# Last mixture of experts: weights stationary and 512 tokens moving, expert weights spread by loads and multiplied by GpSimd

## The edit

The loops are turned round. The stage now takes the tokens in 8 groups of 512 and the inner units in 24 blocks of 128. The weights are stationary, the transposed tokens move 512 at a time, and the hidden values come out with inner units on partitions, as the down product needs them, so that they are not transposed. The token's expert weight now varies along the free dimension: the table of weights is transposed, stored in DRAM (`wd`), and each block loads its two experts' rows spread over the partitions (`wb`). GpSimd multiplies silu(gate) by it, VectorE multiplies by up. The result comes out transposed in two banks, is turned back on TensorE, and is added to the residual, which was kept in DRAM (`kept_x`) and is loaded again, because its place in SBUF serves as scratch. The stage is written out instead of looped.

```diff
-    def load_and_split(self, nc, env, a, grouped):
+    def load_and_split(self, nc, env, a, grouped, on_sync):
...
                 @block.sync
                 def _(sp):
                     sp.dma_start(rn[:], a["L3_ffn_router_w"]).then_inc(r_loaded, 16)
+                    on_sync(sp)
                     sp.wait_ge(grouped.done, grouped.total)
                     for k, (kind, g) in enumerate(pieces):
                         if k >= self.SLOTS:
@@ -3289,50 +3290,386 @@
 def layer3_moe(nc, env, a, grouped, out):
 
...
+    Q4 = 4
+    TOK = Q4 * P
+    GROUPS = NT // Q4
+    ov = out.rearrange("(n b) s d -> (b s) n d", b=P // S)
+    kept_x = nc.dram_tensor("l3_kept_x", [P, NT, D], F32).ap()
+    wd = nc.dram_tensor("l3_token_weights", [E, T], F32).ap()
+    x_saved = [env.sem(f"l3_x_saved{q}") for q in range(GROUPS)]
+
+    def save_x(sp, q):
+        tiles = slice(Q4 * q, Q4 * q + Q4)
+        sp.dma_start(kept_x[:, tiles, :], env.x[:, tiles, :]).then_inc(x_saved[q], 16)
+
     with Stage(env, "l3e") as st:
         w = Layer3Weights(nc, st)
-        w.load_and_split(nc, env, a, grouped)
-
...
-        token_moe(nc, env, "l3f", w.G, w.W, E, load, route1, route_act, route2, gated=True, mult=mult, split=True,
-                  out=out.rearrange("(n b) s d -> (b s) n d", b=P // S))
+        w.load_and_split(nc, env, a, grouped, lambda sp: save_x(sp, 0))
+        UNITS = E * w.I // P
+        N = GROUPS * UNITS
+        PARTS = ((0, 0), (0, 1), (1, 0))
+
+        with Stage(env, "l3f") as sf:
+            HL = 1
+            xt = [[sf.sb(f"xt{u}{i}", [P, Q4, DC, P], F32R) for i in range(2)] for u in range(2)]
+            hh = [sf.sb(f"hh{u}", [P, TOK], F32R) for u in range(2)]
+            hl = [sf.sb(f"hl{u}", [P, TOK], F32R) for u in range(HL)]
+            wb = [sf.sb(f"wb{u}", [P, TOK]) for u in range(2)]
...
+            wts = xr[0:E].rearrange("e k d -> e (k d)")
...
+            ps_g = [sf.ps(f"ps_g{u}", [P, TOK]) for u in range(2)]
+            ps_u = [sf.ps(f"ps_u{u}", [P, TOK]) for u in range(2)]
+            ps_y = [sf.ps(f"ps_y{u}", [P, TOK]) for u in range(DC)]
+            ps_x = sf.ps("ps_x", [P, TOK])
+            ps_l = sf.ps("ps_l", [P, TOK])
...
+            def x_part(q, c, part):
+                return xt[q % 2][part][:, :, c, :]
+
+            def rows_of(q, d):
+                return flat(env.x[:, Q4 * q:Q4 * q + Q4, :])[:, d * TOK:(d + 1) * TOK]
+
+            def h(n):
+                return rows_of(n // UNITS, n % 2)
...
+                    def load_weights_of(n):
+                        q, j = divmod(n, UNITS)
+                        if j == 0:
+                            sp.wait_ge(w_stored, 16 * q + 16)
+                        if n >= 2:
+                            sp.wait_ge(m_done, n - 1)
+                        e = P * j // w.I
+                        cut = (e + 1) * w.I - P * j
+                        toks = slice(TOK * q, TOK * q + TOK)
+                        sp.dma_start(wb[n % 2][0:cut], wd[e:e + 1, toks].to_broadcast([cut, TOK])).then_inc(wb_loaded[n % 2], 16)
+                        sp.dma_start(wb[n % 2][cut:P], wd[e + 1:e + 2, toks].to_broadcast([P - cut, TOK])).then_inc(wb_loaded[n % 2], 16)
+
+                    def store_weights(q):
+                        sp.wait_ge(w_taken, q + 1)
+                        sp.dma_start(wd[:, TOK * q:TOK * q + TOK], wts).then_inc(w_stored, 16)
+
+                    def load_x(q, half):
+                        first = Q4 * q + 2 * half
+                        if half == 0:
+                            sp.wait_ge(w_stored, 16 * min(q + 2, GROUPS))
...
+                        sp.wait_ge(x_saved[q], 16)
...
+                        sp.wait_ge(y_added, 2 * q + half + 1)
...
+                    store_weights(0)
+                    for n in range(N):
+                        q, j = divmod(n, UNITS)
+                        load_weights_of(n)
+                        if n == 1:
+                            for k in range(1, GROUPS):
+                                save_x(sp, k)
+                        if q and j == 0:
+                            load_x(q - 1, 0)
+                        if q and j == 6:
+                            store_out(q - 1, 0)
+                            load_x(q - 1, 1)
+                        if q and j == 16:
+                            store_out(q - 1, 1)
+                        if j == 22 and q + 1 < GROUPS:
+                            store_weights(q + 1)
+                    for half in range(2):
+                        load_x(GROUPS - 1, half)
+                        store_out(GROUPS - 1, half)
+                    sp.wait_ge(stored, 16 * 2 * GROUPS)
+
...
+                    def turn_w(q):
+                        pe.wait_ge(w_ready, q + 1)
+                        for k in range(Q4):
...
+                        q, j = divmod(n, UNITS)
+                        factors = [(c, i, m) for c in range(DC) for i, m in PARTS]
+                        for m, (c, i, part) in enumerate(factors):
+                            ins = nc.tensor.matmul(bank[n % 2][:].rearrange("p (k n) -> p k n", k=Q4), parts[part][:, c, j * P:(j + 1) * P],
+                                                   x_part(q, c, i), start=(m == 0), stop=(m == len(factors) - 1))
+                        ins.then_inc(ready, 1)
...
+                    def gate(n):
...
+                    def up(n):
+                        if n >= 2:
+                            pe.wait_ge(h_done, n - 1)
...
+                        pe.wait_ge(lo_ready, n + 1)
+                        if q and j == 0:
...
+                        for d in range(DC):
+                            for m, (i, part) in enumerate(PARTS):
+                                right = hl[n % HL][:] if i else hh[n % 2][:]
+                                ins = nc.tensor.matmul(ps_y[d][:], w.down_parts[part][:, j, d * P:(d + 1) * P], right,
+                                                       start=(j == 0 and m == 0), stop=(j == UNITS - 1 and m == len(PARTS) - 1))
+                        ins.then_inc(dn_done, 1)
+
...
+                            for d in range(DC):
+                                toks = slice((2 * half + k) * P, (2 * half + k + 1) * P)
+                                ins = nc.tensor.transpose(ps_x[:, k * D + d * P:k * D + (d + 1) * P], rows_of(q, d)[:, toks], env.ident[:])
+                        ins.then_inc(y_turned, 1)
...
+                    for k in range(Q4):
+                        turn_x(0, k)
+                        if k:
+                            logits(0, k - 1)
+                    logits(0, Q4 - 1)
+                    for n in range(N):
+                        q, j = divmod(n, UNITS)
+                        gate(n)
+                        up(n)
+                        if n >= 1:
+                            down(n - 1)
+                        if n == 0:
+                            turn_w(0)
+                        if q and j in (3, 13):
+                            turn_y(q - 1, j // 13)
+                        if q + 1 < GROUPS:
+                            if j in (5, 7, 9, 11):
+                                turn_x(q + 1, (j - 5) // 2)
+                            if j in (6, 8, 10, 12):
+                                logits(q + 1, (j - 6) // 2)
+                            if j == 20:
+                                turn_w(q + 1)
...
+                    def silu(n):
+                        act.wait_ge(g_ready, n + 1)
+                        if n >= 2:
+                            act.wait_ge(lo_ready, n - 1)
+                        nc.scalar.activation(h(n), ps_g[n % 2][:], ACT.Silu).then_inc(sg_ready, 1)
+
+                    def high(n):
+                        act.wait_ge(h_done, n + 1)
+                        if n >= 2:
+                            act.wait_ge(dn_done, n - 1)
+                        nc.scalar.activation(hh[n % 2][:], h(n), ACT.Copy).then_inc(hi_ready, 1)
...
+                    for n in range(N):
+                        q, j = divmod(n, UNITS)
+                        silu(n)
+                        high(n)
...
+                @block.gpsimd
+                def _(pool):
+                    prepare(pool, env)
+                    for n in range(N):
+                        pool.wait_ge(wb_loaded[n % 2], 32 * (n // 2) + 32)
+                        pool.wait_ge(sg_ready, n + 1)
+                        nc.gpsimd.tensor_tensor(h(n), h(n), wb[n % 2][:], ALU.mult).then_inc(m_done, 1)
...
+                @block.vector
+                def _(vec):
...
+                    def product(n):
+                        vec.wait_ge(u_ready, n + 1)
+                        vec.wait_ge(m_done, n + 1)
+                        nc.vector.tensor_tensor(h(n), h(n), ps_u[n % 2][:], ALU.mult).then_inc(h_done, 1)
+
+                    def low(n):
+                        vec.wait_ge(hi_ready, n + 1)
+                        if n >= HL:
+                            vec.wait_ge(dn_done, n - HL + 1)
```

(240 more changed lines are left out.)

## The computation

```python
def _L3_ffn_ref(hidden_states, router_w, w_gate, w_up, w_down):
    x = hidden_states.reshape(-1, Hd)          # 4096 x 256, after a layer norm
    logits = x @ router_w.T                    # 32 experts
    probs = jax.nn.softmax(logits.astype(jnp.float32), axis=-1)
    rw, sel = jax.lax.top_k(probs, 8)
    rw = rw / jnp.sum(rw, axis=-1, keepdims=True)
    def body(acc, operand):
        e, wg, wu, wd = operand
        w_e = jnp.sum(jnp.where(sel == e, rw, jnp.zeros_like(rw)), axis=-1)
        h = jax.nn.silu(x @ wg) * (x @ wu)
        return (acc + h @ wd * w_e[:, None], None)
...
x = x + _L3_ffn_ref(_layernorm(x, axis=-1), L3_ffn_router_w, L3_ffn_w_gate, L3_ffn_w_up, L3_ffn_w_down)
```

## The kernel as it stood

| what | value |
|---|---|
| median of 3 runs | 3580.45 us |
| profiled execution | 3580.95 us, span 3579.2 us |
| TensorE matmuls (PE) busy over the span | 2930.8 us (82%) |
| weight loads (PEld), VectorE (DVE), ScalarE (ACT), GpSimd (POOL) | 2203.1, 2082.2, 1470.1, 672.8 us |
| weights of the last mixture loaded and split, first normalized tile | VectorE from 2645.61 us on |
| last mixture, 3000 to 3200 us: PE, PEld, DVE, ACT, POOL busy | 200.00, 198.12, 106.47, 71.79, 0.00 us, granted clock 1.00 |
| last down product of TensorE begins | 3572.46 us |

### One profiled run, no edit

One profiled execution on the slowest core, in us unless ns is written; L12 is line 12 of the kernel. 1 busy time (PEld: TensorE's weight loads), 2 busy tenths in 40 slices (PEclk: granted clock), 3 DMA queues, 4 the chain that ended last, 5 costly groups with the idle time before them and its releaser, 6 DMA issues. The chain is left out here.

```text
span 3579.2 us, 73284 instructions
## 1 busy us (share of the span) xinstructions
PE 2930.8 (82%) x23331; PEld 2203.1 (62%) x23363; DVE 2082.2 (58%) x4917; ACT 1470.1 (41%) x3335; POOL 672.8 (19%) x674
## 2 busy tenths in 40 slices
PE   1999999996886674599956659859549999999999
PEld 0344444444765332467644548748349999999999
DVE  7899999973643677521355511364655555555554
ACT  0677777784222332223323316414143333333332
POOL 3122222100011665030310150354500000000000
PEclk9999999998998898599977579979879999999999
DMA  6133333315111100311230024322030000000000
GB/s 187 37 103 104 104 104 104 103 44 169 29 26 32 27 21 7 109 58 62 67 126 1 19 93 145 115 82 73 2 106 1 6 6 6 6 0 6 6 6 7
DMA packets 220434, 206.73 MB, mean 58 GB/s; under 512 B 44227, under 2 KB 200544, under 8 KB 220278
## 3 DMA queue, kind: packets, MB, share of 16 engines
q1 hardware_dynamic: 211062, 179.57, 16.8%
q0 software_dynamic: 9216, 25.12, 2.1%
HBM read 130.17 MB, written 79.04 MB: 58 GB/s over the span
## 5 line engine op out<-in xcount | busy, mean ns | idle before, releaser
L683 DVE TENSOR_REDUCE l0a_mx<-l0a_ps_a 128x4 f32<-128x1024 f32 x512 | 597.0, 1216 | 58.8 <-PE l0a_ps_a L559 52.3
L648 ACT ACTIVATE l0a_pr<-l0a_ps_e 128x512 f32<-128x512 f32 x1024 | 534.3, 600 | 116.3 <-PE l0a_ps_e L570 116.1
L3332 DVE SCALAR_TENSOR_TENSOR l3f_sg<-l3f_sg,l3f_wt,l3f_ps_u 128x96 f32<-128x96 f32 x1024 | 253.0, 309 | 305.5 <-ACT l3f_sg L924 305.5
L924 ACT ACTIVATE l3f_sg<-l3f_ps_g 128x384 f32<-128x384 f32 x256 | 125.9, 492 | 568.2 <-PE l3f_ps_u L837 567.9
L570 PE MATMUL l0a_ps_e<-l0a_q,l0a_k 128*128 128x256 bf16 x2048 | 325.1, 277 | 4.9 <-ACT l0a_pr L648 4.9
L837 PE MATMUL l3f_ps_g<-l3e_gate,l3f_xt 128*128 128x384 f32 x1536 | 315.9, 340 | 0.0
L837 PE MATMUL l3f_ps_u<-l3e_up,l3f_xt 128*128 128x384 f32 x1536 | 309.2, 335 | 0.0
L837 PE MATMUL l3f_ps_y<-l3e_down,l3f_ht 128*128 128x256 f32 x1536 | 306.0, 295 | 1.2 <-DVEq L989 1.2
L586 PE MATMUL l0a_ps_m<-l0a_pr,l0a_v 128*20 128x256 f32 x4096 | 272.4, 384 | 0.1
L837 PEld LDWEIGHTS l3f_ps_u<-l3e_up,l3f_xt 128*128 128x128 f32 x1536 | 270.9, 188 | 0.0
L570 PEld LDWEIGHTS l0a_ps_e<-l0a_q,l0a_k 128*128 128x128 bf16 x2048 | 146.4, 98 | 196.6 <-ACT l0a_pr L648 129.0
(11 more groups left out here) (534 smaller groups left out, 5336.3 us busy)
## 6 DMA issues: line engine op xcount, KB each, us to landing
l0a_q<-l0a_qs SPq DMA_DIRECT2D x128, 96.0 KB
l0a_k<-l0a_ks SPq DMA_DIRECT2D x128, 96.0 KB
slots_in<-zero SPq DMA_DIRECT2D x1, 10240.0 KB, 33.1
l2e_xi<-slots_in SPq DMA_DIRECT2D x80, 128.0 KB, 2.0
slots_out<-l2e_yo SPq DMA_DIRECT2D x80, 128.0 KB, 1.7
l3w_raw<-l_grouped SPq DMA_DIRECT2D x16, 384.0 KB, 3.7
wbuf<-in_L_ffn_W_dram SPq DMA_DIRECT2D x4, 1408.0 KB, 12.6
l0a_o_rows<-l0a_raw SPq DMA_DIRECT2D x128, 40.0 KB
```

The lines of the kernel that those rows point to most:

```text
L648: nc.scalar.activation(pr[(i % 2) * G + g][:], ps_e[n % EB][:], ACT.Exp).then_inc(e_done, 1)
L683: nc.vector.tensor_reduce(mx[t % 2][:, :, 2 * gp:2 * gp + 2, i].rearrange("p c g -> p g c"), ps_a[gp][:], AX.X, ALU.max).then_inc(a_free, 1)
L924: nc.scalar.activation(sg[g % 2][:], ps_g[g % 2][:, 0:W], ACT.Silu).then_inc(sems.sg_ready, 1)
L3332: c.step(nc.vector.scalar_tensor_tensor(h[:, cols], sg[:, cols], w.wt[u][:, k:k + 1], ps[:, cols], ALU.mult, ALU.mult))
```

## Measured

Change in run time: -1.8%.

The kernel takes 3514.35 us (3512.57 to 3515.49) in place of 3581.15 us measured beside it: a ratio of 0.9816, 95% interval 0.9805 to 0.9828, so 66.8 us less. The forecast was 3530, between 3500 and 3570.

The account below looks back on a forecast made before the run. TensorE was taken to bound the stage: its work falls by some 94 us, about 44 come back in start, stores, end and stalls, so a gain near 50 and 3530 us, 8 times in 10 between 3500 and 3570.

Parts of the forecast that it names:

- the new pace: In the steady stage, eighteen matmuls of 512 columns make 4.09 us a block, 785 us for 192 blocks.
- longer matmuls: In the stage's matmuls, the same columns streamed 512 wide take 785 us against 806 before: 21 less.
- TensorE's total: Over the stage, TensorE's own work falls by some 94 us, through transposes removed and matmul time saved.
- small stalls: At the table loads of Exp and the changes of token group, about 12 us come back.
- what comes back at the two ends: Time given back at the stage's beginning and finish: about 14, 8 and 10 us.
- start: First 512 tokens' routing, weights through DRAM and back, then the elementwise chain, with nothing to overlap: about 14 us back.
- residual stores: Stores of 3.5 MB queued ahead of the third block's weights: about 8 us back, at 2.9 us per half MB.
- end: At the stage's finish, two additions, stores and a load in series: about 10 us back.
- The strongest way to the other side: GpSimd and VectorE slow each other, elementwise work takes some 4.7 us and sets the pace: near 3620 us; slower overall 0.08.
- the ring: One block's serial silu 0.6, GpSimd 1.1, VectorE 0.69, ScalarE copy 0.6, hand-overs 0.4: about 3.4 us, under TensorE's 4.09.
- What was feared: In each block's elementwise work, GpSimd and VectorE slow each other, so it takes some 4.7 us.

## Looking back

### Why the prediction was right, and which of its terms were off

**The main cause of the 66.8 us gained is work taken from TensorE, which sets the pace before and after.** From 3000 to 3200 us it was busy for 200.00 us before and for 198.13 after. Before, a group of 384 inner units for 128 tokens took 3.48 us of matmuls without a gap, 0.33 of it three transposes. The new order needs no transpose of hidden values. With 768 transposes put back into the new kernel as idle work the time went from 3514.35 to 3595.82 us, 81.5 more and 0.5% above the kernel before. With 508 of the 768 left out of the kernel before, it took 3536.86 us against 3579.35, 42.5 less. So the whole gain goes with them.

**The forecast of the new pace held: 4.09 us for a block of 128 inner units and 512 tokens, measured 4.08.** The prediction drew a line through 119 ns for 256 moving columns and 173 for 384 and read 227 for 512; the chain shows 226.7. With the gate and up matmuls cut back to 256 tokens, at the same number of columns, the kernel took 3542.72 us, 28.4 more, and each such matmul 119.6 ns. So about 13 ns a matmul stand beside the columns (256 at 2.4 GHz are 106.7 ns), and fewer, longer matmuls gave 23 us: 256 x 3.15 = 806.4 before against 192 x 4.08 = 783.4. The Trainium skill (TensorE: Matmul & The Clock Gate, "Back-to-back issue gap") gives N / 2.4 + 2.5 ns for an isolated matmul, 216 for 512 columns, and about 131 for them in a sustained stream of weight loads and matmuls. By the first, 192 x 18 matmuls would take 746 us, an estimate. The trace agrees with neither: this stream, with a new weight load before every matmul, goes at 226.7 ns.

**TensorE's total was about right: 94 us less forecast, 97 found.** It is 84.5 (256 x 0.33) for the transposes of hidden values and 23 for longer matmuls, less 10.6 for 96 transposes of outputs and weights at 0.11 each. Per 512 tokens the pace went from 115.20 to 104.34 us, 86.9 in all, so some 10 us of small stalls went against it, where 12 were forecast. Most of them are of a kind that was named. Once in each group but the last, ScalarE runs Exp for the next group's routing between two table loads, the next silu comes late, and TensorE waits 0.79 to 1.27 us for hidden values, 6.3 in all:

```profile
2832.11 1.28 ACT L3529 ACT_TABLE_LOAD   x1
...
2833.41 0.31 ACT L3529 ACTIVATE l3f_lg<-l3f_lg 128x128 f32<-128x128 f32 x1
2833.74 1.28 ACT L3541 ACT_TABLE_LOAD   x1
...
2835.77 1.29 POOL L3578 TENSOR_TENSOR x_res<-x_res,l3f_wb 128x512 f32<-128x512 f32 x1 [5.13 <-ACT x_res L3541]
...
2839.39 0.70 PE L3472 MATMUL l3f_ps_y<-l3f_hh,l3e_down 128*128 128x512 f32 x2 [0.79 <-DVE l3f_hl L3633]
```

**The term that was mis-sized is what comes back at the two ends: 32 us forecast (start 14, residual stores 8, end 10), 21 measured.** It is most of why 50 us were forecast and 67 came. The end cost 7.3: from the start of the last down product to the end of the span it is 14.1 us (3496.74 to 3510.8) against 6.7 before (3572.46 to 3579.2). The weights' stage, from the issue of the router's load to the last split, took 39.6 us (2601.22 to 2640.80) in place of 37.9 (2604.08 to 2641.97), with one residual store ahead of its loads. The start, stores included, has the remaining 12 instead of 22. With the stores spread over later blocks the kernel took 3508.68 us, and its start was 3.1 us shorter, so the stores are about 3 of the 12 and the rest about 9 in place of 14.

The stores were the step reasoned wrongly. The prediction quoted 2.9 us for each half MB, but seven such stores one after the other would be 20 us, so its 8 does not follow from that row. In the trace SyncE issued the seven in 7.17 us, and the third block's weights behind them landed 5.98 us after their issue, where the median of such loads is 2.6 to 3.0. They did hold GpSimd up: it waited 8.63 us, the last 3.6 of them for the weights alone. But TensorE had the gate and up products of two more blocks to do and waited 2.03. A wait of a side engine was booked as if it were TensorE's.

**The strongest way to the other side was judged rightly, and it is near.** It was that the elementwise work sets the pace in TensorE's place. Silu, GpSimd, VectorE and ScalarE's copy form a ring that a block must finish before the next silu. It was put at 3.4 us, with GpSimd's multiplication at 1.1 and the handing over at 0.4. The multiplication took 1.30, and the handing over about 0.2, so the two misses cancel and the ring stays under TensorE's 4.08. With the multiplication done twice the ring took 4.74 us and set the pace, and the kernel took 3640.50 us, 60 more than before the change; about 3620 had been forecast for a ring of 4.7.

What was feared, GpSimd and VectorE slowing each other, is real but rare here. In 162 of the 192 blocks VectorE stood idle while GpSimd multiplied, so the mean of 1298 ns says little about it. In the seven blocks where VectorE worked on the next group's token weights at the same time, the multiplication took 1.44 to 1.45 us in place of 1.29. The Trainium skill (GPSIMD Engine Reference, "Engine selection") puts GpSimd at about half of VectorE's speed for two inputs, and the trace agrees: 1298 ns against 693 for VectorE's subtraction of the same size.

### What to carry to other kernels

Where TensorE runs without a gap, count its matmuls by kind and ask which exist only to change a layout: 768 transposes were worth more than the whole gain. Price a new width of matmul from the chain, as columns and a fixed part, not from the mean of the pipelined records (a 512-column matmul shows 390 to 399 ns busy and takes 226.7). Before booking a DMA wait as lost time, see what else that engine was waiting for, which engine stands in it, and what the engine that sets the pace still has to do.

### What the runs showed of the hardware that was not expected

TensorE's clock was low at the new start. Between 2650 and 2700 us the granted clock was 0.83 (0.98 before). From 2670.2 to 2672.7, after a wait of 6.47 us, it was 0.50, which is the lower level, 1.2 GHz. Six gate matmuls there took 2.76 us; in the same view six later ones take 1.52. With the stores spread the same six took 1.82.

GpSimd and VectorE slowed each other where both multiplied at once. VectorE's scaling of the next group's token weights takes 0.29 us in the first group, where GpSimd is idle. In the other seven it ran beside GpSimd's multiplication, and both took longer:

```profile
3047.84 1.45 POOL L3578 TENSOR_TENSOR x_res<-x_res,l3f_wb 128x512 f32<-128x512 f32 x1 [2.09 <-ACT x_res L3541]
...
3048.70 0.74 DVE L3621 TENSOR_TENSOR l3f_lg<-l3f_lg,l3f_tot 128x128 f32<-128x128 f32 x1
```

What the two contend for no run here shows.

Taking two of three transposes from the kernel before gave 42.5 us, where 508 x 0.11 = 56 were expected. Single groups then waited (a down product 0.38 us after the start of its transpose), 0.45 us a tile. The old order was nearer to that limit than a chain of nothing but matmuls tells. In the group looked at, VectorE's addition of the finished tile's output ended last; whether it did in the others was not tried.
